# One batch's load split in two, a smaller constant and more warm-up products in a LoRA update kernel

**Profiler page.** How to read it: one execution, slowest core, us unless ns; L and a number is a source line. 1 busy time by engine, 2 the same in 40 slices (tenths; PEclk the granted TensorE clock), 3 DMA queues, 4 the chain that set the end, 5 groups by cost and what they waited for, 6 DMA issues and landing times.

```text
span 227.6 us, 2477 instructions
## 1 busy us (share of the span) xinstructions
PE 206.2 (91%) x1088; PEld 74.1 (33%) x1088; DVE 85.0 (37%) x106; ACT 24.7 (11%) x62; POOL 3.0 (1%) x12
## 2 busy tenths in 40 slices
PE   7499999999999999999999999999799998987800
PEld 3155556443434333323232232322222312222200
DVE  2000010000000100148579484894942866554910
ACT  2000020000011000213120121202201300111000
POOL 0000040000000000000000000000000000000000
PEclk9889999999999999999999999999859999799555
DMA  6999999999999999999999999999999999999995
GB/s 221 433 428 441 409 475 420 420 418 464 409 449 400 441 446 403 443 443 441 415 412 420 432 435 428 423 432 429 432 432 419 438 429 429 449 420 449 412 426 245
DMA packets 5626, 95.65 MB, mean 420 GB/s; under 512 B 624, under 2 KB 624, under 8 KB 624
## 3 DMA queue, kind: packets, MB, share of 16 engines
q1 hardware_dynamic: 3456, 60.82, 62.8%
q10 hardware_dynamic: 2160, 34.69, 35.8%
HBM read 61.95 MB, written 33.55 MB: 420 GB/s over the span
## 4 chain that ended last, share of the span: by engine, by line
PE 63%; DMA 21%; DVE 11%; ACT 1%; issue 0%
PE y_ps L223 25%; DVE xs L478 10%; PE bx_ps L262 9%; DMA out_y<-xs 9%; DMA xs<-in_x 8%; PE m_ps L293 8%; PE y_ps L308 8%; PE y_ps L215 7%; DMA head_sb<-in_head 4%; PE m_ps L284 2%; PE y_ps L216 2%; PE bx_ps L269 1%; PE y_ps L244 1%; ACT m_sb L423 1%; DVE g_scaled L468 0%; PE y_ps L235 0%
## 5 line engine op out<-in xcount | busy, mean ns | idle before, releaser
L478 DVE TENSOR_TENSOR xs<-y_ps,xs 128x1024 f32<-128x1024 f32 x64 | 75.1, 1219 | 39.6 <-PE y_ps L308 39.4
L223 PE MATMUL y_ps<-xs,head_sb 128*128 128x512 f32 x128 | 57.5, 598 | 0.0
L308 PE MATMUL y_ps<-xr,m_sb 16*128 16x512 f32 x256 | 46.0, 680 | 2.4 <-ACT m_sb L423 1.4
L262 PE MATMUL bx_ps<-xs,b_sb 128*32 128x512 f32 x256 | 34.1, 635 | 1.6 <-DMA xs<-in_x 1.6
L223 PEld LDWEIGHTS y_ps<-xs,head_sb 128*128 128x128 f32 x128 | 23.5, 190 | 30.9 <-issue 30.9
L293 PE MATMUL m_ps<-up_sb,g_scaled 128*16 128x512 f32 x256 | 30.0, 602 | 0.2 <-DVE g_scaled L468 0.2
L308 PEld LDWEIGHTS y_ps<-xr,m_sb 16*128 16x128 f32 x256 | 14.6, 192 | 28.7 <-DVE xs L478 14.3
L215 PE MATMUL y_ps<-xs,head_sb 128*128 128x512 f32 x32 | 18.0, 647 | 2.9 <-DMA head_sb<-in_head 2.9
L458 DVE TENSOR_REDUCE neg_max<-m_ps 128x1 f32<-128x8 f32 x8 | 1.3, 159 | 40.5 <-PE m_ps L275 40.5
L262 PEld LDWEIGHTS bx_ps<-xs,b_sb 128*32 128x32 f32 x256 | 6.9, 113 | 24.5 <-issue 24.5
L293 PEld LDWEIGHTS m_ps<-up_sb,g_scaled 128*16 128x16 f32 x256 | 7.1, 99 | 22.2 <-issue 21.1
(11 more groups left out here) (34 smaller groups left out, 41.6 us busy)
## 6 DMA issues: line engine op xcount, KB each, us to landing
out_y<-xs ACTq DMA_DIRECT2D x12, 2048.0 KB, 20.1
xs<-in_x SPq DMA_DIRECT2D x4, 4096.0 KB, 24.9
xs<-in_x SPq DMA_DIRECT2D x8, 2048.0 KB, 18.6
xs<-in_w_main SPq DMA_DIRECT2D x4, 2048.0 KB, 26.2
xs<-in_w_main SPq DMA_DIRECT2D x2, 4096.0 KB, 19.9
out_y<-xs ACTq DMA_DIRECT2D x2, 4096.0 KB, 18.8
xs<-in_w_gq SPq DMA_DIRECT2D x4, 1280.0 KB, 12.5
up_sb<-in_up SPq DMA_DIRECT2D x1, 4096.0 KB, 29.8
```

The lines of the kernel that those rows point to most:

```text
L223: mm = nc.tensor.matmul(y_ps[:, j * S:(j + 1) * S], a_sb[:, n, :], w_ring[:, at, j * S:(j + 1) * S], start=(n == 0), stop=(n == C - 1))
L262: mm = nc.tensor.matmul(bx_ps[at:at + TILE, :], b_sb[:, b, c * R:c * R + TILE], chunks(b, c), start=(c < 4), stop=(c >= C - 4))
L308: mm = nc.tensor.matmul(y_ps[:, bank * S:(bank + 1) * S], m_sb[rows, b % 2, i * P:(i + 1) * P], xr[rows, b % 2, :], start=True, stop=True)
L478: nc.vector.tensor_tensor(at, y_ps[:, pair:pair + 2 * S], at, ALU.add).then_inc(y_added, 1)
```

**Starting point.**

- time, median of 3 runs: 229.18 us (229.07 to 229.34)
- the profiled execution: its own time / its span: 229.4 us / 227.6 us
- TensorE matmul busy: 206.2 us, 91% of the span
- VectorE busy: 85.0 us, 37%
- DMA, mean over the span: 95.65 MB at 420 GB/s
- HBM read / written: 61.95 MB / 33.55 MB
- load of the constants (`head`): 1104.5 KB, 8.7 us to landing

**Computes.**

```python
c      = einsum(einsum(x, B[id]), A[id])              # rank 16
base   = einsum(c, W_org)                             # [2048, 2048]
q      = c.mean(axis=1) @ Wq.T                        # [8, 128]
coeffs = softmax(q @ keys.T / sqrt(128))              # 8 experts
delta  = sum_e coeffs[e] * (c @ down[e]) @ up[e]      # rank 64 each
y      = x + base + delta
```

**Modification.** The load of x 2 becomes two loads of half a batch. Its first half goes out when W's chunk 11 is used, right ahead of the first half of x 4, whose own wait moves from chunk 9 to chunk 11; its second half takes the place of the whole load. The constant for the sum over partitions arrives as 32 columns instead of 128, and VectorE copies it to four places. The warm-up has six products instead of three.

```diff
-        sum_sb = head_sb[:, AW:AW + P]
+        sum_one = head_sb[:, AW:AW + TILE]
+        sum_sb = sb("sum_sb", [P, P // TILE, TILE])
...
+            def load_early(h):
+                sp.dma_start(chunks(EARLY, h * HC, HC), half_in_dram(x, EARLY, h)).then_inc(early_in[h], 16)
...
             load_whole_x(1)
-            sp.wait_ge(w_used, 10)
+            sp.wait_ge(w_used, 12)
+            load_early(0)
             load_x(4, 0)
             sp.wait_ge(w_used, 14)
-            load_whole_x(2)
+            load_early(1)
             sp.wait_ge(w_used, C)
             load_whole_x(3)
...
-                if b < WHOLE:
+                if b == EARLY:
+                    if q % HQ == 0:
+                        pe.wait_ge(early_in[q // HQ], 16)
+                elif b < WHOLE:
                     if q == 0:
                         pe.wait_ge(x_whole[b], 16)
...
             def add_quarters(b):
                 pe.wait_ge(xq_done, b + 1)
-                nc.tensor.matmul(bx_ps[:, :], sum_sb, xq[:, :], start=True, stop=True).then_inc(x_mm, 1)
+                if b == 0:
+                    pe.wait_ge(sum_set, 1)
+                nc.tensor.matmul(bx_ps[:, :], sum_sb[:, :, :].rearrange("p n m -> p (n m)"), xq[:, :], start=True, stop=True).then_inc(x_mm, 1)
...
             pe.wait_ge(zeros_set, 1)
-            for i in range(3):
+            for i in range(6):
                 nc.tensor.matmul(m_ps[:, :], xq[:, 0:P], xq[:, :], start=True, stop=True)
...
+            nc.vector.tensor_copy(sum_sb[:, :, :],
+                                  sum_one.unsqueeze(1).broadcast_to([P, P // TILE, TILE])).then_inc(sum_set, 1)
             dve.wait_ge(gq_used, C)
...
-    consts = np.zeros((P, P + E + R + 1), np.float32)
-    consts[:, P:P + E] = keys.T
+    consts = np.zeros((P, TILE + E + R + 1), np.float32)
+    consts[:, TILE:TILE + E] = keys.T
```

More of the change, by code:

```diff
@@ L31, in lora_ffn @@
     K = GW - ER
-    E = HW - AW - P - R - 1 - NB
+    E = HW - AW - TILE - R - 1 - NB
     LAST = NB - 1
@@ L35, in lora_ffn @@
     WHOLE = 4
+    EARLY = 2
     RING = 10
@@ L66, in lora_ffn @@
         g_scaled = sb("g_scaled", [P, KE, R])
-        sum_sb = head_sb[:, AW:AW + P]
-        keys_sb = head_sb[:, AW + P:AW + P + E]
-        row_sb = head_sb[:, AW + P + E:AW + P + E + R]
-        adapter_sb = head_sb[:, AW + P + E + R:AW + P + E + R + 1]
+        sum_one = head_sb[:, AW:AW + TILE]
+        keys_sb = head_sb[:, AW + TILE:AW + TILE + E]
+        row_sb = head_sb[:, AW + TILE + E:AW + TILE + E + R]
+        adapter_sb = head_sb[:, AW + TILE + E + R:AW + TILE + E + R + 1]
+        sum_sb = sb("sum_sb", [P, P // TILE, TILE])
         ids_i = head_sb[:, HW - NB:HW].bitcast(I32)
@@ L104, in lora_ffn @@
         WHOLE_Y = (5, 6)
+        early_in = [sem(f"early_in{h}") for h in range(XH)]
         b_in = sem("b_in")
@@ L112, in lora_ffn @@
         ids_cast = sem("ids_cast")
+        sum_set = sem("sum_set")
         pick_set = sem("pick_set")
@@ L549, in by_quadrant @@
         return t.reshape(-1, C // 4, 4, P).transpose(0, 2, 1, 3).reshape(-1, D)
-    consts = np.zeros((P, P + E + R + 1), np.float32)
-    consts[:, P:P + E] = keys.T
+    consts = np.zeros((P, TILE + E + R + 1), np.float32)
+    consts[:, TILE:TILE + E] = keys.T
     for row in range(P):
         if row % TILE < R:
-            consts[row, row % TILE:P:TILE] = 1
-        consts[row, P + E + row % R] = 1
-        consts[row, P + E + R] = row // R
+            consts[row, row % TILE] = 1
+        consts[row, TILE + E + row % R] = 1
+        consts[row, TILE + E + R] = row // R
     gq = np.concatenate([down.transpose(1, 0, 2).reshape(D, E * RE), Wq.T], axis=1)
```

**Estimate beforehand.** The prediction took the DMA engines, not TensorE, to bound the kernel, the end being bytes over rate: 229.18 us less 0.11 us for the smaller constant, all else swallowed, gives 229.1 us, range 228.3 to 229.9.

**Outcome.** The edit hardly moved the run time (+0.22%).

The changed kernel took 229.85 us, median of 22 runs (229.35 to 230.33); the kernel before, run beside it, took 229.35 us (228.95 to 229.76). The ratio is 1.0022, 95% interval 1.0016 to 1.0028: slower by half a microsecond, where in effect no change (a gain of 0.1 us) was forecast. The 229.85 us themselves lie at the upper edge of the forecast range of 228.3 to 229.9 us.

A forecast was written before the change was run, and what follows sets the result against it.

The forecast's parts named there:

- DMA and not TensorE sets the end: Whole kernel: DMA engines bound it, busy share 1.02 at 435 GB/s, with a backlog to the end; TensorE's 91% does not.
- moving and halving the loads opens no gap: Load queue past 78 us: x 1's load lands near 90 us, so x 4's first half going some 8 us later costs nothing.
- TensorE gains from the clock: From 9.5 to 13.4 us: granted clock 0.56; at full clock this work takes 2.2 us, 1.7 less.
- the 10.4 us of passes that stay slow: Warm-up: twelve passes take up to 10.4 us, ending near 11.9 us, 2.3 us late for the first chunk.
- the smaller constant is worth 0.11 us: Load of constants: 96 columns fewer, 49 KB of 95.65 MB, saves 0.11 us at 430 GB/s.
- the saturated DMA queues swallow whatever TensorE gains or loses at the start: From the start on: TensorE between 1.7 us ahead and 0.6 us behind, with no effect on the end.
- bytes over rate: End of the kernel: set by the bytes moved over the DMA rate, 95.65 MB less 49 KB at 430 GB/s.
- one pipe of 430 GB/s: All DMA traffic: the saving of 49 KB was turned into 0.11 us at a single rate of 430 GB/s.
- a lower DMA rate: Whole kernel, strongest way to a slower end: a third of a percent on the mean rate gives 229.9 us; slower had 0.18.
- the extra transfer: Loads: one more transfer, named as one source of a mean DMA rate lower by a third of a percent, 229.9 us.
- another mix of loads and stores: DMA queues: a different mix, named as the other source of a mean rate lower by a third of a percent, 229.9 us.

**Why the forecast of no change was wrong, and what held.**

The main cause: the extra warm-up put TensorE 1.9 us ahead, the halved load of x 2 let this lead pass without a wait, and so the first stores went out 1.9 us earlier; in a kernel bound by its DMA engines that was no gain but a loss of 0.2%. With both parts the kernel took 1.0022 times as long as before, with the small and with the old sum matrix alike (229.85 us against 229.35, and 229.80 against 229.36). With more warm-up alone it took 1.0004 (0.9991 to 1.0018), but there TensorE waited 1.15 us for the whole x 2 and kept only 0.9 us of its lead up to the store of y 1's first half. With the loads alone it took 0.9992 (0.9977 to 1.0006), in a profiled execution in which TensorE was 1.2 us behind. With the loads changed and the lead won by leaving two products out instead of by warm-up, it took 1.0018 (1.0005 to 1.0032). So the lead costs where the halved load lets it through. That neither part costs anything by itself is not shown: the upper end for more warm-up alone is 1.0018.

What held:

- That DMA and not TensorE sets the end. With the last batch of the kernel before delayed by 1.8 us, the time rose by only 0.1 us, 1.0005 (0.9991 to 1.0019).
- That moving and halving the loads opens no gap. The DMA share from 70 to 87 us is 1.01 (1.02 before), and the loads alone show no loss.
- That TensorE gains from the clock: the forecast had it between 1.7 us ahead and 0.6 us behind. The warm-up took 7.8 us, not the 10.4 us of passes that stay slow; the granted clock from 9.5 to 13.4 us is 1.00 instead of 0.56. The products with W begin at 26.76 us instead of 28.63, 1.87 us earlier, a little more than the forecast's upper end.

That the smaller constant is worth 0.11 us agrees with the runs, but they are too coarse to show it: the smaller sum matrix alone took 0.9996 (0.9986 to 1.0006), which is 0.1 us less and allows no gain.

What failed is one step of the forecast: that the saturated DMA queues swallow whatever TensorE gains or loses at the start, so that the end stays at bytes over rate. They swallowed the late last batch; they did not swallow the early start, which cost 0.5 us. The forecast took 16 DMA engines for one pipe of 430 GB/s. In the two profiled executions the mean engine finished 0.1 us earlier and the last one 0.8 us later, and the kernel ended with the last one. The section "Why a DMA increments its semaphore by 16 and not by 1" of the Trainium skill's page "DMA: Bandwidth & Descriptors" says that the engines of one transfer finish independently and only the full count of 16 means that all data landed. The trace agrees: the last store closes on its engines over 2.3 us before and over 3.4 us after. These two executions overstate the loss, though: the difference of the medians is 0.5 us, and near 55 us, ahead of any store, the engine furthest behind was already 1.9 us behind the mean in the changed kernel, where it was 1.3 us in the kernel before. In the changed kernel with the old sum matrix that lag was 1.2 us and the last engine finished only 0.25 us later than in the kernel before, in an execution among its fastest; its ratio by the medians is 1.0022 all the same.

How the order changes, as far as the traces go: before, the load of x 4's second half was issued 0.2 us ahead of the store of y 1's first half (119.49 and 119.71 us). After, the store goes 2.0 us ahead (117.84 and 119.81); the load cannot go earlier, since it waits for the first store of y 0, which was itself issued 1.9 us earlier but lands on its last engine at 119.3 instead of 119.0 us, among the packets of x 3. The engines then serve the store first, and that load lands 1.1 us later on the mean engine. The section "Queues, rings and completion order" of the same page of the Trainium skill has each engine take turns between the queues that have work; the trace agrees, 16 KB packets of store and load alternate on an engine wherever both wait. In the kernels where that store landed first, 10 to 14 later store packets took up to 0.94 us instead of 0.61, nearly all where the engine had just closed a load; in the changed kernel six of them, and a seventh at 123.6 us, sit on the engine that finishes last and cost it 1.2 us. With the load first there were none, or six.

That these lengthened packets are the half microsecond is not shown, and some runs speak against it as the whole account. More warm-up alone has 14 of them and took only 1.0004. In three kernels with the load first, 13 to 41 load packets lengthened instead, and their mean engine finished 0.5 us later than that of the kernel before, with ratios of 1.0005 to 1.0009. A pause of 1.7 us before the stores, meant to take the lead away, left the store 0.09 us ahead of the load and gave 1.0013 (1.0001 to 1.0026), which decides nothing. Why a packet lengthens, and which of these effects makes up the half microsecond, stays open.

For a slower end the forecast had named a lower DMA rate, from the extra transfer or from another mix of loads and stores. The extra transfer was not the cause: the loads alone took 0.9992 (0.9977 to 1.0006). The other mix comes close to what happened, but not as a lower rate: up to 222 us the changed kernel's engines moved no fewer bytes. The longer wait for a load near 164 us (3.5 us instead of 1.6) and the lower clock behind it aren't the cause either, since they make the last store 0.45 us late, and a delay of 1.8 us there costs 0.1 us by the medians and 0.44 us at the upper end of the interval, so that 0.45 us is worth 0.11 us at most.

**What to carry to other kernels.**

Where the DMA share reads 1.0 from start to end, time won on a compute engine need not be neutral: it can move stores ahead of loads, and the transfer that everything waits for lands when the slowest of 16 engines is through. Look there at the order of issue of the two queues, not only at the backlog, and try the parts of a change together as well as apart: here neither more warm-up nor the moved loads showed a clear loss alone, and the two together cost 0.2%. See in each part's trace how far it brought TensorE: more warm-up alone lost half of its lead in a wait, so it tested only half.

**What the runs showed of the hardware.**

- An instruction fetch costs one DMA engine about 1.5 us. The page of the profile counts eight packets on the instruction queue, 0.13 MB, so 16 KB each; in both kernels each took 0.91 to 1.11 us where a 16 KB data packet takes 0.61, and the data packet behind it was 0.4 to 0.5 us longer. In the kernel before, each fetch struck another engine. The first comes near 33 us of the span, and in all eleven traces one engine is then 1.2 to 2.1 us behind the mean, most of which such a fetch accounts for. The Trainium skill's page "Runtime: NRT & Kernel Launch", section "Instruction fetch mechanics", has refills in 16 KiB blocks on a DMA queue of the sequencer; the sizes here agree.
- TensorE's pace can be half where the column of the granted clock reads 1.00. In the warm-up of the changed kernel weight loads take 0.34 us up to 5.89 us of the span and 0.19 us from 6.52 us on, with the passes 0.86 and 0.43 us apart, while the column reads 1.00 throughout:

```profile
5.89 0.34 PEld L328 LDWEIGHTS m_ps<-xq 128*128 128x128 f32 x1 [0.52 <-issue]
6.52 0.19 PEld L328 LDWEIGHTS m_ps<-xq 128*128 128x128 f32 x1 [0.29 <-issue]
```
